# One tick of window attention reordered, with V, output, q and k in 64x64 tiles

## The diff under test

On TensorE values and sums move to just behind the scores, the turn is split in two halves with a semaphore each, the first half into a bank of its own, and output, V, q and k come last in the tick. V and output are done as 64x64 tiles instead of 128x128 with block-diagonal weights; V, output, q and k share two banks. ScalarE now spreads V and moves q and k of the item before, ahead of the inverse sums and the exponentials. GpSimd masks k of item c-1. VectorE divides item c-4 in place of c-5, behind both subtractions, and the residual comes after q and k. The width transform writes into a score bank.

```diff
-        qk_banks, score_banks = bank("qk_banks", 2), bank("score_banks", 4)
-        value_bank, v_bank = bank("value_bank"), bank("v_bank")
+        proj_banks, score_banks = bank("proj_banks", 2), bank("score_banks", 4)
+        value_bank, turn_bank = bank("value_bank"), bank("turn_bank")
+        qk_out, v_out, heads_out = (proj_banks[:].rearrange("p (b n) -> p b n", b=2)[:, :, lo:hi]
+                                    for lo, hi in ((0, 2 * P), (2 * P, 3 * P), (3 * P, 4 * P)))
+        v_out = v_out.rearrange("p b (h u m) -> p b h u m", h=2, u=UN)
+        modes_out = score_banks[:, 3 * 512 + 2 * P:3 * 512 + 3 * P]
...
             def scores(s, t):
                 if not live(s, -1, t):
                     return
 
                 wait_item(pe, kh_ok, s, -1, NC, t + 1)
+                wait_item(pe, shift_ok, s, -1, 2 * NC, 2 * t)
+                wait_item(pe, probs_ok[1], s, -1, NC, t - 1)
                 wait_item(pe, qk_ok, s, -1, NC, t + 1)
-                wait_item(pe, shift_ok, s, -1, 2 * NC, 2 * t)
-                wait_item(pe, probs_ok, s, -1, NU, UN * (t - 1))
                 for twin in range(UP):
-                    for odd in range(2):
+                    for ab in range(2):
                         for half in range(2):
                             for g in range(2):
                                 rows = slice(64 * half + 32 * g, 64 * half + 32 * g + 32)
...
+            def turn(s, t, u):
+                if not live(s, -1, t):
+                    return
+
+                if u == 0:
+                    wait_item(pe, probs_ok[0], s, -1, NC, t)
+                    wait_item(pe, shift_ok, s, -1, 2 * NC, 2 * t + 1)
+                else:
+                    wait_item(pe, shift_ok, s, -1, 2 * NC, 2 * t + (3 if live(s, -1, t + 1) else 2))
+                    wait_item(pe, probs_ok[1], s, -1, NC, t)
+                for twin in range(UP):
+                    for g in range(2):
+                        o = (2 * twin + g) * P
+                        last = nc.tensor.transpose((turn_bank, score_banks)[u][:, o:o + P],
+                                                   shifted[:, t % 2, u, g, twin].rearrange("p h n -> p (h n)"),
+                                                   ident[:])
+                last.then_inc(turn_ps[u], 1)
 
             def project_out(s, c):
                 off, r = ended(c)
                 if not live(s, off):
                     return
 
-                wait_item(pe, heads_ok, s, off, NC, NC)
-                wait_item(pe, x1_ok, s, off, PS, r)
                 if live(s, -1, c - 1):
                     wait_item(pe, qk_ok, s, -1, NC, c)
+                    wait_item(pe, vd_ok, s, -1, NC, c)
+                wait_item(pe, x1_ok, s, off, PS, r)
+                wait_item(pe, heads_ok, s, off, NC, NC)
                 for i in range(2):
-                    tok = heads[:, (s + off) % 2, 2 * r + i].rearrange("p w j -> p (w j)")
-                    last = nc.tensor.matmul(qk_banks[:, 512 * i + 3 * P:512 * i + 4 * P], tok, w_out[:], start=True, stop=True)
+                    for half in range(2):
+                        for ab in range(2):
+                            rows = slice(64 * ab, 64 * ab + 64)
+                            tok = heads[rows, (s + off) % 2, 2 * r + i].rearrange("p w j -> p (w j)")[:, 64 * half:64 * half + 64]
+                            last = nc.tensor.matmul(heads_out[64 * half:64 * half + 64, ab, C * i:C * i + C], tok,
+                                                    w_out[rows, C * ab:C * ab + C], start=True, stop=True)
                 last.then_inc(out_ps, 1)
+
+            def project_v(s, c):
+                if not live(s, -1, c):
+                    return
+
+                wait_item(pe, qk_ok, s, -1, NC, c)
+                wait_item(pe, vd_ok, s, -1, NC, c)
+                wait_item(pe, xt_sum, s, -1, NG, c // 2 + 1)
+                for pair in range(CH):
+                    to = 64 * (pair % 2)
+                    for ab in range(2):
+                        rows = slice(64 * ab, 64 * ab + 64)
+                        nc.tensor.matmul(v_out[to:to + 64, ab, :, pair // 2], xt[rows, (s - 1) % XT, CH * c + pair, :],
+                                         w_v[rows, :], start=True, stop=True)
+
+            def project_qk(s, c):
+                if not live(s, -1, c):
+                    return
+
+                tok = xt[:, (s - 1) % XT, CH * c:CH * (c + 1), :]
+                for i in range(2):
+                    for odd in range(2):
+                        for ab in range(2):
+                            rows, to = slice(64 * ab, 64 * ab + 64), 64 * (ab ^ odd)
+                            last = nc.tensor.matmul(qk_out[to:to + 64, ab, P * i:P * i + P], w_qk[rows, i, 64 * ab:64 * ab + 64],
+                                                    tok[rows, odd::2, :], start=True, stop=True)
+                last.then_inc(qk_ps, 1)
 
             def tick(s, c):
                 scores(s, c - 2)
-                if c in (3, 7) and live(s, -3):
-
-                    wait_item(pe, y_ok, s, -3, 2, c // 4 + 1)
+                if c in (2, 6):
+                    width_transform(s, c // 4)
+                values(s, c - 4)
+                turn(s, c - 3, 0)
+                turn(s, c - 3, 1)
                 project_out(s, c)
                 project_v(s, c)
                 project_qk(s, c)
-                if c in (2, 6):
-                    width_transform(s, c // 4)
-                turn(s, c - 3)
-                values(s, c - 4)
...
+            def spread_v(s, t):
                 if not live(s, -1, t):
                     return
 
-                for u in range(UN):
-                    unit = UN * t + u
-                    wait_item(act, turn_ps, s, -1, NU, unit + 1)
-                    wait_item(act, value_ps, s, -1, NC, t - 1)
-                    nc.scalar.activation(probs[:, t % 2, u].rearrange("p w g a n -> p (w g a n)"), score_banks[:, 512 * u:512 * u + 512], ACT.Exp)\
-                        .then_inc(probs_ok, 1)
+                off, r = ended(t % NC)
+                strip = s if t >= 0 else s - 1
+                wait_item(act, qk_ps, s, -1, NC, t + 1)
+                if live(strip, off):
+                    wait_item(act, x1_ok, strip, off, PS, r + 1)
+                wait_item(act, value_ps, s, -1, NC, t - 7)
+                for odd in range(2):
+                    for h in range(2):
+                        src = v_out[64 * odd:64 * odd + 64, :, h].rearrange("p b u (g k) -> p b (u g) k", k=HD)
+                        dst = v_diag[64 * h:64 * h + 64, t % NC, :, odd].rearrange("p b u g h k -> p b (u g) h k")
+                        last = nc.scalar.activation(dst[:, :, :, h, :], src, ACT.Copy)
+                last.then_inc(vd_ok, 1)
...
             def tick(s, c):
-                move_qk(s, c)
+                spread_v(s, c - 1)
                 if c in (2, 6):
                     move_modes(s, c // 4)
-                exponentials(s, c - 3)
-                spread_v(s, c)
+                move_qk(s, c - 1)
                 inverse_sums(s, c - 4)
+                exponentials(s, c - 3, 1)
+                exponentials(s, c - 3, 0)
                 if c % 2 == 1:
                     square(s, c)
 
...
-            def less_maximum(s, t, half):
+            def less_maximum(s, c, half):
+                t = c - 2
                 if not live(s, -1, t):
                     return
 
+                if half == 1 and c in (2, 6) and live(s, -3):
+                    wait_item(dve, y_ok, s, -3, 2, c // 4 + 1)
                 wait_item(dve, score_ps, s, -1, NC, t + 1)
                 rows = score_banks[:, 1024 * half:1024 * half + 1024].rearrange("p (g a n) -> p g a n", g=2, n=N)[:, :, 0:CH]
                 nc.vector.tensor_reduce(peak[:, t % 2, half], rows, axis=AX.X, op=ALU.max).then_inc(peak_ok, 1)
 
                 wait_item(dve, peak_ok, s, -1, 2 * NC, 2 * t + half + 1)
-                wait_item(dve, turn_ps, s, -1, NU, UN * (t - 1))
+                wait_item(dve, turn_ps[half], s, -1, NC, t - 1)
                 nc.vector.tensor_tensor(shifted[:, t % 2, half].rearrange("p g w h n -> p g (w h) n"), rows,
                                         peak[:, t % 2, half].unsqueeze(3).to_broadcast([P, 2, CH, N]),
                                         ALU.subtract).then_inc(shift_ok, 1)
...
                 if not live(s, off):
                     return
 
+                if live(s, -1, c):
+                    wait_item(dve, qk_ps, s, -1, NC, c + 1)
                 wait_item(dve, out_ps, s, off, PS, r + 1)
-                if live(s, -1, c):
-                    wait_item(dve, qk_ok, s, -1, NC, c + 1)
-                if c in (2, 6) and live(s, -3):
-                    wait_item(dve, y_ok, s, -3, 2, c // 4 + 1)
                 slot = (s + off) % RING
                 if r == 0:
                     dve.wait_ge(loaded[slot], ((s + off) // RING + 1) * 16)
```

(102 more changed lines are left out.)

33 lines of the change are left out of this document (6 added, 27 removed).

## The program it belongs to

```python
# x: (4, 512, 512, 64) f32
x = x + window_attention(gn(x))   # layer 0
x = x + spectral_conv(gn(x))      # layer 1: 32 x 17 modes of a 2-D FFT, mixed by W_real + i W_imag

def window_attention(v):          # 8x8 windows: B = 4*64*64 windows of N = 64 tokens, 64 channels
    x = windows(v) + modulator
    q, k, v = split(x @ w_qkv.T + b_qkv)          # 4 heads of 16 channels
    attn = softmax((q * 16 ** -0.5) @ k.T)
    return unwindow((attn @ v) @ w_proj.T + b_proj)
```

## The kernel as it stood

| | before |
|---|---|
| time, median of 3 runs | 2894.37 us (2887.44 to 2899.38) |
| profiled execution: its own time / span of the slowest core | 2895.22 us / 2893.4 us |
| spans of the 8 cores | 2865.5 to 2893.4 us |
| TensorE busy / its weight loads | 2742.8 us (95%) / 1938.2 us (67%) |
| VectorE / ScalarE / GpSimd busy | 2016.1 us (70%) / 2068.3 us (71%) / 1557.1 us (54%) |

### One profiled run, no edit

The page is one execution under the profiler, slowest core; times in us unless marked ns, Lnnn a source line. Parts: engine busy times, 40 slices in busy tenths (PEclk is TensorE's granted clock), DMA queues, the critical chain, the costliest instruction groups (busy, mean ns, idle before and its releaser), DMA issues. The chain is left out here.

```text
span 2893.4 us, 137318 instructions; the slowest of 8 cores (2865.5 to 2893.4 us)
## 1 busy us (share of the span) xinstructions
PE 2742.8 (95%) x57838; PEld 1938.2 (67%) x57838; DVE 2016.1 (70%) x3383; ACT 2068.3 (71%) x5095; POOL 1557.1 (54%) x2058
## 2 busy tenths in 40 slices
PE   8888999999999999999999999999999999997994
PEld 1116777777777777777777777777777777776742
DVE  8995777767677777777777777777777777771263
ACT  5656787778778788888888877888887887871110
POOL 0004666666666666666666666666666666652000
PEclk9998999999999999999999999999999999996555
DMA  9993221121111111111122222222222222215699
GB/s 314 338 313 101 84 89 64 63 63 63 63 63 63 64 54 59 62 57 59 61 78 92 92 88 82 92 93 93 93 93 92 93 92 92 78 51 192 224 324 337
DMA packets 68405, 330.44 MB, mean 114 GB/s; under 512 B 26132, under 2 KB 27028, under 8 KB 31448
## 3 DMA queue, kind: packets, MB, share of 16 engines
q1 hardware_dynamic: 67800, 321.66, 32.5%
HBM read 254.26 MB, written 67.37 MB: 111 GB/s over the span
## 5 line engine op out<-in xcount | busy, mean ns | idle before, releaser
L781 DVE TENSOR_REDUCE peak<-score_banks 128x8 f32<-128x512 f32 x1024 | 702.7, 686 | 601.8 <-PE score_banks L576 601.8
L854 POOL TENSOR_SCALAR k_heads<-qk_sb,b_q,head_mask 128x256 f32<-128x256 f32 x1024 | 557.8, 554 | 607.7 <-ACT qk_sb L730 607.4
L785 DVE TENSOR_TENSOR shifted<-score_banks,peak 128x512 f32<-128x512 f32 x1024 | 708.0, 691 | 35.1
L730 ACT ACTIVATE qk_sb<-qk_banks,b_q 128x512 f32<-128x512 f32 x512 | 354.6, 693 | 415.7 <-PE qk_banks L547 412.9
L592 PE MATMUL score_banks<-ident,shifted 128*128 128x128 f32 x4096 | 560.9, 280 | 11.1 <-issue 6.4
L718 ACT ACTIVATE v_diag<-v_bank 64x128 f32<-64x128 f32 x2048 | 553.2, 270 | 18.0
L692 ACT ACTIVATE probs<-score_banks 128x512 f32<-128x512 f32 x1024 | 552.4, 596 | 12.1 <-PE score_banks L592 11.8
L592 PEld LDWEIGHTS score_banks<-ident,shifted 128*128 128x128 f32 x4096 | 439.1, 140 | 102.1 <-DVE shifted L785 70.3
L880 POOL TENSOR_TENSOR sum_sq<-sum_sq,sq 128x512 f32<-128x512 f32 x256 | 326.2, 1274 | 247.2 <-ACT sq L740 247.2
L889 POOL TENSOR_TENSOR shared<-shared,mod_cur 128x512 f32<-128x512 f32 x256 | 324.9, 1270 | 194.9 <-DVE w_qk L831 194.9
L576 PEld LDWEIGHTS score_banks<-k_heads,qk_sb 32*64 32x64 f32 x16384 | 241.7, 131 | 233.5 <-issue 222.3
(11 more groups left out here) (127 smaller groups left out, 2305.0 us busy)
## 6 DMA issues: line engine op xcount, KB each, us to landing
p_x<-in_x SPq DMA_DIRECT2D x64, 1024.0 KB, 7.6
shared<-in_x_t SPq DMA_DIRECT2D x64, 1024.0 KB, 5.6
xs<-in_x SPq DMA_DIRECT2D x64, 1024.0 KB, 5.6
x<-xs SPq DMA_DIRECT2D x28, 1024.0 KB, 5.6
room<-in_w_mix SPq DMA_DIRECT2D x6, 2176.0 KB, 17.2
shared<-x SPq DMA_DIRECT2D x8, 1024.0 KB, 21.1
early_w<-x SPq DMA_DIRECT2D x8, 1024.0 KB, 17.1
room<-x SPq DMA_DIRECT2D x8, 1024.0 KB, 17.0
```

The costliest lines, as they stand in the source:

```text
L781: nc.vector.tensor_reduce(peak[:, t % 2, half], rows, axis=AX.X, op=ALU.max).then_inc(peak_ok, 1)
L785: nc.vector.tensor_tensor(shifted[:, t % 2, half].rearrange("p g w h n -> p g (w h) n"), rows, peak[:, t % 2, half].unsqueeze(3).to_broadc ...
L854: last = nc.gpsimd.tensor_scalar(k_heads[:, c % 4, :, :, h, :], qk_sb[:, c % 4, :, 1], b_q[:, 1:2], head_mask[:, h:h + 1], ALU.add, ALU.mult)
```

## Expected

TensorE's work and the scores-to-turn path were both taken as nearly tight. Path terms 2.31, 0.45, 0.15, 0.54, 0.60 give 4.05 us against 4.35; 512 ticks save 154 us, about 145 kept: 2750 us, 8 in 10 between 2665 and 2870.

## On the chip

The kernel now needs 2.0% more time.

| | before | after |
|---|---|---|
| time, median of 4 runs | 2895.1 us (2887.44 to 2899.38) | 2954.26 us (2949.19 to 2967.88) |
| ratio, with its 95% interval | | 1.0201 [1.0172, 1.0231] |
| profiled execution: its own time / span | 2895.22 / 2893.4 us | 2954.42 / 2952.6 us |
| TensorE busy, records of matmuls | 2742.8 us, 57838 | 2549.1 us, 70126 |

Slower by 2.0%, 59 us; 145 us less had been forecast. In the experiments, medians are of all executions and ratios of those in which no die ran at a lower clock than the other.

What follows compares the result with a forecast made beforehand.

Steps and rivals of the forecast that it cites:

- TensorE's own work and the path from the scores through VectorE to the turn: Pass of 512 ticks, before: TensorE busy 397.68 of 400 us; scores, maximum, subtraction, turn take 2.31 us; both nearly tight.
- 0.27 us each for V and output in 64x64 tiles: TensorE, each tick: output and V, 0.55 and 0.54 us between starts before, would take 0.27 us each in 64x64 tiles.
- the new undisturbed tick: Pass of 512 ticks: path 2.31, half turn 0.45, tile change 0.15, output and V 0.54, q and k 0.60: 4.05 us.
- more instruction traffic and the few ticks that are filled otherwise: Pass of 512 ticks: allowance taken off the 154 us saving, of which about 145 us was kept.
- The strongest way to slower: ScalarE's V spreading and exponentials wait, idle about 1 us a tick: 4.7 us, about 2955 us; slower in all 0.15.

## Review

### Why the prediction was wrong

In short: the cause of the slower time is TensorE's instructions. The change adds 50 of them to a tick and takes work away, so TensorE uses up a block of 256 before the next has come, and then stands still: 213 us of 1770 per core after the change, 19 us before.

It said that TensorE's own work and the path from the scores through VectorE to the turn are both nearly tight before the change. That was right: with the new order alone, V and output left in 128x128, the plain tick stayed at 4.35 us.

It took 0.27 us each for V and output in 64x64 tiles. Right: 0.23 and 0.29 us from start to start.

It put the new undisturbed tick at 4.05 us against 4.35. Right: over all cores the plain ticks of the kernel after without such a stall have a median of 4.06 us.

It kept 145 of 154 us, leaving 9 us "for more instruction traffic and the few ticks that are filled otherwise", a size for which it gave no row. This is the step that failed: instruction traffic cost not up to 9 us but 266. TensorE's instructions come in blocks of 256, and the change makes 273 per tick out of 223, while the tick's work shrinks. By core, stalls over 0.6 us for the next block took 213 us of 1770 after the change and 19 us before: 0.57 us a tick against 0.05, in four ticks of ten instead of one of twenty. All 1218 of them on the eight cores stand at the same place in a block and end about 1.4 us after a packet of the instruction queue landed. In 512 ticks the growth is 266 us lost; the rest of the tick fell from 4.57 to 4.16 us, 212 us gained. The difference, 54 us, is most of the 59 us measured.

That this is the cause is shown from both sides. With the new order and tiles kept and the value matmuls merged, the same columns in 48 instructions fewer (all four pairs of windows then use the V of the first), the kernel took 2709 and 2713 us, 0.931 of before: 0.20 us of stalls a tick instead of 0.57. With nothing but the sums cut into more matmuls in the old kernel, the same columns and results in 48 instructions more, it took 3131 us, 1.0745 of before, and stalls took 0.37 us a tick instead of 0.05. Not all of it is these stalls: they are 0.37 of the 0.47 us that the first run took off the tick, and 0.32 of the 0.42 us that the second added; the rest is open. The trial that was to part bytes from matmuls, with idle waits, failed, since an instruction that only waits costs about 0.1 us itself. So the place and the end of the stalls rest on the traces, not on a run that changed only the bytes.

All kernels side by side, means of the eight cores from 430 to 2200 us, ticks counted from scores to scores (a count by VectorE's instructions on the slowest core gives up to 0.05 us more):

| | instructions a tick | us a tick | of it stalls | us a block of 256, stalls left out |
|---|---|---|---|---|
| before | 223 | 4.62 | 0.05 | 5.2 |
| new order alone | 225 | 4.50 | 0.07 | 5.0 |
| after, values merged | 225 | 4.26 | 0.20 | 4.6 |
| before, sums cut | 271 | 5.04 | 0.37 | 4.4 |
| before, sums, q and k cut | 303 | 5.14 | 0.39 | 4.0 |
| after | 273 | 4.72 | 0.57 | 3.9 |
| after, values merged, idle waits | 273 | 8.71 | 0 | 8.2 |
| before, idle waits | 271 | 10.24 | 0 | 9.7 |

The shorter a block lasts, the more is lost to stalls; the number of instructions by itself does not order the rows.

The Trainium skill ("Runtime: NRT & Kernel Launch", section "Instruction fetch mechanics") says that instructions are refilled in 16 KiB blocks of 256 by a DMA queue of their own. The trace agrees: packets of 16384 bytes, 567 for 145145 instructions. It also calls the cost of crossing a block mostly hidden. That holds for the kernel before (19 us of 1770), not for the one after (213 us), and the measurement decides.

The stalls come far more often while strips are loaded or stored. Take each block of 256 from one instruction number 187 to the next, on all eight cores, with the share of DMA time that other transfers used meanwhile. In the kernel after, of 1849 blocks with under 5% in use 23% ended in a stall, and of 1034 with over 30% in use 62%; in the kernel before, 1 of 1542 and 137 of 947. Blocks of the kernel after lasted 4.0 us (median) in the first case and 4.8 us in the second. DMA busy tenths and GB/s in 40 slices from 1401 to 1407 us, ahead of and in the stall of the slowest core that ended at 1405.7:

```profile
DMA  5799999999999970400000000000200000000000
GB/s 218 328 382 437 437 437 382 437 437 437 437 437 382 492 328 0 109 0 0 0 0 0 0 0 0 0 0 0 55 0 0 0 0 0 0 0 0 0 0 0
```

The load fills the engines until about 1403.2. By its record the instruction packet starts at 1403.53 and lands at 1404.49; TensorE's next instruction, a wait, starts at 1405.70, and the scores at 1405.81. That the load held this packet back is likely from the order of times, not shown.

TensorE's granted clock was at its lower level (1.2 GHz) for 42 to 75 us of the 1800 from 600 to 2400 us on the eight cores, where it was for 0 to 3 us before. Even if all of that time ran at half the speed it is under 40 us, small beside the stalls. With the sums cut in the old kernel it was 48 to 61 us, so it comes with the stalls; which brings the other is not shown.

The strongest way to slower that was named, ScalarE idle about 1 us a tick behind its new waits, gave 2955 us, the measured time, by a cause that did not act. Merging the values alone took the time to 0.931 of before with all of ScalarE's waits in place. The number was met by chance.

The new order had a gain of its own that the prediction did not see: 2.5%, mostly since the width transform, in two ticks of eight, no longer adds 0.69 us to its tick but 0.25.

### What to carry to other kernels

Before cutting matmuls into smaller tiles, count TensorE's instructions in one tick, weight loads and float32's doubled records included, and work out how long 256 of them last. Here blocks of 5 us and more lost next to nothing, most of it while strips were loaded; 4.6 us lost 0.2 us a tick, and 3.9 us lost 0.57, more than the columns saved gave back. In the profile such stalls look like TensorE idle on "issue" in the middle of a group, on a kernel whose other engines all wait for TensorE. Where instructions are the limit, one matmul of 256 columns over a stepped access pattern is worth more than four of 64.

### What the runs showed of the hardware

- Every stall of TensorE over 0.6 us from 430 to 2200 us stood at the same instruction number modulo 256 (187), in all six kernels that had such stalls and on all cores, and ended 1.25 to 1.55 us (9 of 10) after the packet landed.
- 32 weight loads and 32 matmuls in small tiles go out in 0.47 us, 7 ns each, while an instruction in the same queue that only waits on two semaphores long passed costs 94 to 117 ns.
- With those waits TensorE's granted clock was at its lower level for 812 to 893 us of the 1770 (a mean of 0.75 on the slowest core), while TensorE was busy for 1333.10 us.
- 16 matmuls of 64 columns, 32-column weights, took as long as 4 of 256 columns (0.56 and 0.55 us from start to start).
